# A state-space layer with routed experts on one core: own orders for the first and last bodies, other shares of the products, more PSUM banks at both ends

**Profiler page.** One profiled execution on the slowest core, in us unless ns is written; L12 is line 12 of the kernel. 1 busy time (PEld: TensorE's weight loads), 2 busy tenths in 40 slices (PEclk: granted clock), 3 DMA queues, 4 the chain that ended last, 5 costly groups with the idle time before them and its releaser, 6 DMA issues.

```text
span 1311.7 us, 21362 instructions
## 1 busy us (share of the span) xinstructions
PE 1190.0 (91%) x7104; PEld 1035.8 (79%) x7104; DVE 1131.2 (86%) x1959; ACT 1018.8 (78%) x2295; POOL 1136.0 (87%) x684
## 2 busy tenths in 40 slices
PE   2466789999999999999999999999999999998987
PEld 1344578889888989888898989888898889887876
DVE  1377879999999999999999999999999999998532
ACT  3477668888989798888989898888889887976332
POOL 6199998999999999999999999999999999999200
PEclk8667879999999999999999999999999999998979
DMA  7302213040402122040404122130404031210000
GB/s 252 129 17 82 65 32 107 9 146 1 146 9 92 63 67 89 25 130 9 138 9 127 28 90 65 57 98 10 145 1 146 9 112 35 86 61 9 9 8 9
DMA packets 36749, 89.31 MB, mean 68 GB/s; under 512 B 4416, under 2 KB 19232, under 8 KB 36512
## 3 DMA queue, kind: packets, MB, share of 16 engines
q1 hardware_dynamic: 35920, 86.83, 20.6%
q10 hardware_dynamic: 720, 1.13, 0.3%
HBM read 83.22 MB, written 4.72 MB: 67 GB/s over the span
## 4 chain that ended last, share of the span: by engine, by line
PE 35%; DVE 27%; POOL 16%; issue 11%; ACT 10%; SPq 1%; DMA 1%; DVEq 0%; POOLq 0%; ACTq 0%
DVE pr L1205 8%; POOL dbx L958 8%; POOL pr L968 7%; PE ups L551 6%; PE yT L427 6%; PE ops L590 6%; PE gps L551 5%; DVE dA L1205 4%; DVE hid L1156 3%; ACT dA L820 3%; PE work L480 3%; PE work L485 2%; DVE work L1030 2%; PE ups L540 2%; PE ups L427 2%
## 5 line engine op out<-in xcount | busy, mean ns | idle before, releaser
L958 POOL TENSOR_TENSOR dbx<-dx,Bb 128x1024 f32<-128x1024 f32 x256 | 609.8, 2382 | 29.2 <-DVE dx L1059 23.7
L968 POOL TENSOR_TENSOR pr<-pr,Cb 128x512 f32<-128x512 f32 x416 | 527.0, 1286 | 47.5 <-DVE pr L1205 47.2
L820 ACT ACTIVATE dA<-dlt,amat 128x256 f32<-128x256 f32 x1024 | 447.1, 474 | 99.0 <-DVE pr L1217 59.0
L1205 DVE TENSOR_TENSOR_SCAN pr<-dA,dbx 128x512 f32<-128x512 f32 x416 | 497.4, 1214 | 26.8 <-POOL dbx L958 20.8
L427 PE MATMUL yT<-idn,pr 128*128 128x128 f32 x2048 | 309.6, 282 | 32.0 <-POOL pr L968 30.0
L427 PEld LDWEIGHTS yT<-idn,pr 128*128 128x128 f32 x2048 | 252.2, 146 | 71.5 <-POOL pr L968 45.4
L590 PE MATMUL ops<-wdn,hT 128*128 128x256 f32 (+1 forms) x896 | 236.7, 382 | 0.0
L590 PEld LDWEIGHTS ops<-wdn,hT 128*128 128x128 f32 (+1 forms) x896 | 154.4, 191 | 11.1
L1156 DVE SCALAR_TENSOR_TENSOR hid<-ups,comb,hid 128x176 f32<-128x176 f32 (+1 forms) x288 | 108.9, 416 | 43.6 <-PE ups L551 41.9
L551 PE MATMUL ups<-wuh,x1Th 128*128 128x352 f32 x320 | 119.8, 374 | 23.0 <-ACT hT L866 11.0
L551 PE MATMUL gps<-wgh,x1Th 128*128 128x352 f32 x320 | 124.7, 390 | 3.9 <-DVE hid L1144 3.9
(11 more groups left out here) (119 smaller groups left out, 2002.5 us busy)
## 6 DMA issues: line engine op xcount, KB each, us to landing
Bb<-bc_scratch SPq DMA_DIRECT2D x64, 512.0 KB, 4.9
Cb<-bc_scratch SPq DMA_DIRECT2D x64, 512.0 KB, 4.1
xr<-resid_dram SPq DMA_DIRECT2D x16, 256.0 KB, 2.8
x<-resid_dram SPq DMA_DIRECT2D x16, 256.0 KB, 2.7
out_dram<-ob SPq DMA_DIRECT2D x16, 256.0 KB, 4.3
wdn<-w_down_dram SPq DMA_DIRECT2D x1, 1664.0 KB, 15.7
wxin<-w_xin_dram ACTq DMA_DIRECT2D x1, 1024.0 KB, 5.4
hid<-w_gate_dram SPq DMA_DIRECT2D x1, 880.0 KB, 6.2
```

The source lines that it names most:

```text
L820: ins = af(dA[m][:, n, :], dlt[:, par, j, :], ACT.Exp, scale=amat[:, j, ns:ns + 1])
L958: nc.gpsimd.tensor_tensor(dbx[:, c % DRING], dx[:, gpar, j, :].unsqueeze(1).broadcast_to([P, QUAD, L]), Bb[:, qd * QUAD:(qd + 1) * QUAD, : ...
L968: nc.gpsimd.tensor_tensor(pr[:, k % PR], pr[:, k % PR], Cb[:, n:n + 2, :], ALU.mult)\
L1205: nc.vector.tensor_tensor_scan(states, decays, dbx[:, c % DRING, n:n + 2, :].rearrange("p n t -> p (n t)"), 0.0, mul, add)\
```

**Old kernel.**

| | us |
|---|---|
| median of three runs | 1314.85 (1311.7 to 1315.0) |
| the profiled execution, its own time | 1313.97 |
| its span | 1311.7 |
| TensorE matmul busy | 1190.0 (91%) |
| VectorE busy | 1131.2 (86%) |
| GpSimd busy | 1136.0 (87%) |
| ScalarE busy | 1018.8 (78%) |
| the first scan starts | 65.59 |
| the last scan starts | 1222.8 |

**Computes.**

```python
x = resid * rsqrt(mean(resid * resid) + eps) * norm_w
skip, x = x @ W_skip.T, x @ W_in.T
x = silu(causal_conv4(x) + conv_b)
delta = softplus(x @ W_d1.T @ W_d2.T + b_d2)
Bt, Ct = x @ W_Bm.T, x @ W_Cm.T
h = exp(delta * A) * h + (delta * x) * Bt      # a scan over 256 tokens, 512 x 16 states
y = sum_n(h * Ct) + x * W_D
x1 = layernorm(resid + resid + (y * silu(skip)) @ W_out.T)
hidden = silu(x1 @ w_gate) * (x1 @ w_up) * combine   # 8 experts of 176 and a shared one of 352
out = layernorm(x1 + hidden @ w_down)
```

**Change tried.** Bodies -2, -1, 0, 1, 14, 15, 16 and 17 get lists of their own on TensorE, ScalarE and VectorE; the bodies between keep the list they had. In body 0 VectorE takes 16 of the 32 products by C, in bodies 1 and 15 it takes 12, elsewhere 6 as before. In body -1 the products use eight banks, those of the scan and of the GLU among them, and the first skip projection moves there from body 0. d1 and B, C get a bank and a semaphore each, in all bodies, and each half starts with its half of x. The halving of the convolution weights and of W_out moves to ScalarE, the exponential of A_log goes to a PSUM bank, and the last of the four weight splits is made by ScalarE and VectorE in bodies -1 and 0. The loads at the start are issued in another order and wxin in two halves. The last group's gate products alternate between gps and dA[0], its up products between dA[1] and yT, while ups keeps the transposed values.

```diff
-    def on_vector(k):
+    def on_vector(g, k):
+        if g.base == 0:
+            return k % 2 == 1
+        if g.base == 1:
+            return k % 8 in (2, 5, 7)
+        if g.base == NG - 1:
+            return k % 8 in (2, 5, 7)
         return k % 16 in (3, 9, 15)
...
-        gps = ps("gps", [P, CH])
+        gps = ps("gps", [P, 512])
...
         staged = (hid[:], slack[:, 0:FEAT], slack[:, FEAT:2 * FEAT],
-                  dbx[:].rearrange("p r n t -> p (r n t)")[:, 0:FEAT])
+                  hT[:].rearrange("p r m t -> p (r m t)")[:, 0:FEAT])
...
-            ("d1", 0, "P", 1, d1_read, 2, 2),
+            ("d1", 0, "P", 1, d1_read, 1, 1),
+            ("bc", 1, "P", 1, bc_read, 1, 1),
...
+        FIRST = {"in1": gps, "d1": yT, "d2_0": dA[0], "d2_1": dA[1], "sp0": work[1], "sp1": work[0],
+                 "in0": work[1], "xnT": work[0], "bc": work[0], "skip0": ops, "skip1": ups}
...
+        def gate_bank(gr, i):
+            return dA[0][:].rearrange("p n t -> p (n t)") if gr.base == NG - 1 and i % 2 else gps[:]
+        def up_bank(gr, i):
+            if gr.base < NG - 1:
+                return ups[:]
+            return yT[:].rearrange("p a t c -> p (a t c)") if i % 2 else dA[1][:].rearrange("p n t -> p (n t)")
...
-            def load_weights():
+            def load_first():
+                sp.dma_start(wxin[:, :, 0:E], w_xin[:, :, 0:E]).then_inc(wx_in, 16)
                 for dst, src in ((wd1, w_d1), (wbc, w_bc), (wd2, w_d2), (bd2, b_d2), (amat, a_log), (wdd, w_dd)):
                     sp.dma_start(dst[:], src).then_inc(w_in, 16)
-                for n in range(2 * KD):
-                    sp.dma_start(staged[n], (w_gate, w_up)[n // KD][:, n % KD, :]).then_inc(wgu_in[n], 16)
+                sp.dma_start(wxin[:, :, E:2 * E], w_xin[:, :, E:2 * E]).then_inc(wz_in, 16)
+                for n in range(KD):
+                    sp.dma_start(staged[n], w_gate[:, n, :]).then_inc(wgu_in[n], 16)
+            def load_rest():
+                for n in range(KD):
+                    sp.dma_start(staged[KD + n], w_up[:, n, :]).then_inc(wgu_in[KD + n], 16)
                 for dst, src in ((wout, w_out), (wrt, w_router), (lower, tri)):
...
                 def up(f, i):
-                    if i == 0:
+                    if f.base == NG - 1:
+                        if i == 0:
+                            pe.wait_ge(x1T_low, f.count(1, 1))
+                        if i >= 2:
+                            pe.wait_ge(h_done, f.count(STEPS, i - 1))
+                    elif i == 0:
...
+                special = {
+                    -1: [
+                        (0, "P", lambda: (xnorm_turn(), in_proj(0, 0))),
+                        (3, "P", lambda: in_proj(0, 1)),
+                        (6, "P", lambda: in_proj(1, 0)),
+                        (8, "P", lambda: in_proj(1, 1)),
+                        (15, "P", lambda: skip(q, 0, 0)),
+                        (17, "P", lambda: skip(q, 0, 1)),
+                        (22, "P", lambda: bc(0)),
+                        (23, "P", lambda: d1(0)),
+                        (25, "P", lambda: d1(1)),
+                        (27, "P", lambda: (bc(1), d2(0))),
+                        (29, "P", lambda: d2(1)),
+                    ],
...
+                work_of = special.get(g.base, steady)
...
+            act.wait_ge(prep, 1)
+            af(warm[:], eps[:], ACT.Sqrt).then_inc(prep_act, 1)
+            for dst, src in ((idn, ident), (normw, norm_w), (convw, conv_w), (convb, conv_b)):
                 act.dma_start(dst[:], src).then_inc(w0_in, 16)
...
+                    -1: [
+                        (0, "P", lambda: (halve_conv(), copy_xnT(0))),
+                        (3, "P", lambda: copy_xnT(1)),
+                        (4, "P", lambda: exp_alog()),
+                        (5, "P", lambda: (conv_copy(0), conv_scale(0, 0))),
...
+                        (8, "P", lambda: (conv_scale(1, 1), conv_sig(0))),
+                        (12, "R", lambda: mean_square(r, 0)),
...
```

More of the change, by code:

```diff
@@ L324, in build @@
         PLACE = {u[0]: i for i, u in enumerate(USES)}
[L326 to L330, removed]
+        USES_AT = {
+            -1: [
+                ("xnT", 0, "P", 1, xnT_done, 2, 2),
+                ("in0", 1, "P", 1, xa_done, 2, 1),
+                ("in1", 2, "P", 1, xa_done, 2, 2),
+                ("skip0", 3, "P", 1, sk_done, 2, 1),
+                ("bc", 0, "P", 1, bc_read, 1, 1),
+                ("d1", 5, "P", 1, d1_read, 1, 1),
+                ("sp0", 1, "P", 1, dlt_done, 2, 1),
+                ("d2_0", 6, "P", 1, d2_read, 8, 4),
+                ("sp1", 0, "P", 1, dlt_done, 2, 2),
+                ("d2_1", 7, "P", 1, d2_read, 8, 8),
+            ],
+            0: [
+                ("skip1", 4, "S", 0, sk_done, 2, 2),
+                ("xnT", 0, "P", 1, xnT_done, 2, 2),
+                ("in0", 1, "P", 1, xa_done, 2, 1),
+                ("in1", 1, "P", 1, xa_done, 2, 2),
+                ("d1", 0, "P", 1, d1_read, 1, 1),
+                ("d2_0", 0, "P", 1, d2_read, 8, 4),
+                ("bc", 1, "P", 1, bc_read, 1, 1),
+                ("yb0", 1, "S", 0, yg_done, J, 1),
+                ("d2_1", 1, "P", 1, d2_read, 8, 8),
+                ("sp0", 0, "P", 1, dlt_done, 2, 1),
+                ("yb1", 1, "S", 0, yg_done, J, 2),
+                ("sp1", 1, "P", 1, dlt_done, 2, 2),
+            ],
+            1: [
+                ("skip0", 0, "S", 0, sk_done, 2, 1),
+                ("skip1", 1, "S", 0, sk_done, 2, 2),
+                ("xnT", 0, "P", 1, xnT_done, 2, 2),
+                ("yb2", 0, "F", -1, yg_done, J, 3),
+                ("in0", 1, "P", 1, xa_done, 2, 1),
+                ("yb3", 0, "F", -1, yg_done, J, 4),
+                ("outp", 0, "F", -1, ln1_inv, 2, 2),
+                ("in1", 1, "P", 1, xa_done, 2, 2),
+                ("x1T", 0, "F", -1, x1T_low, 1, 1),
+                ("d1", 0, "P", 1, d1_read, 1, 1),
+                ("bc", 1, "P", 1, bc_read, 1, 1),
+                ("yb0", 1, "S", 0, yg_done, J, 1),
+                ("d2_0", 0, "P", 1, d2_read, 8, 4),
+                ("d2_1", 1, "P", 1, d2_read, 8, 8),
+                ("sp0", 0, "P", 1, dlt_done, 2, 1),
+                ("yb1", 1, "S", 0, yg_done, J, 2),
+                ("sp1", 1, "P", 1, dlt_done, 2, 2),
+            ],
+            NG - 2: [
+                ("skip0", 0, "S", 0, sk_done, 2, 1),
+                ("skip1", 1, "S", 0, sk_done, 2, 2),
+                ("xnT", 0, "P", 1, xnT_done, 2, 2),
+                ("yb2", 0, "F", -1, yg_done, J, 3),
+                ("in0", 1, "P", 1, xa_done, 2, 1),
+                ("yb3", 0, "F", -1, yg_done, J, 4),
+                ("outp", 0, "F", -1, ln1_inv, 2, 2),
+                ("in1", 1, "P", 1, xa_done, 2, 2),
+                ("x1T", 0, "F", -1, x1T_low, 1, 1),
+                ("d1", 0, "P", 1, d1_read, 1, 1),
+                ("bc", 1, "P", 1, bc_read, 1, 1),
+                ("yb0", 1, "S", 0, yg_done, J, 1),
+                ("d2_0", 0, "P", 1, d2_read, 8, 4),
+                ("d2_1", 1, "P", 1, d2_read, 8, 8),
+                ("sp0", 0, "P", 1, dlt_done, 2, 1),
+                ("yb1", 1, "S", 0, yg_done, J, 2),
+                ("sp1", 1, "P", 1, dlt_done, 2, 2),
+            ],
+            NG - 1: [
+                ("skip0", 0, "S", 0, sk_done, 2, 1),
+                ("skip1", 1, "S", 0, sk_done, 2, 2),
+                ("yb2", 0, "F", -1, yg_done, J, 3),
+                ("yb3", 0, "F", -1, yg_done, J, 4),
+                ("outp", 0, "F", -1, ln1_inv, 2, 2),
+                ("yb0", 1, "S", 0, yg_done, J, 1),
+                ("x1T", 0, "F", -1, x1T_low, 1, 1),
+                ("yb1", 1, "S", 0, yg_done, J, 2),
+                ("yb2", 0, "S", 0, yg_done, J, 3),
+            ],
+            NG: [
+                ("yb3", 0, "F", -1, yg_done, J, 4),
+                ("outp", 0, "F", -1, ln1_inv, 2, 2),
+                ("x1T", 0, "F", -1, x1T_low, 1, 1),
+            ],
+            NG + 1: [
+            ],
+        }
@@ new lines, in build, with bank @@
+        FIRST = {"in1": gps, "d1": yT, "d2_0": dA[0], "d2_1": dA[1], "sp0": work[1], "sp1": work[0],
+                 "in0": work[1], "xnT": work[0], "bc": work[0], "skip0": ops, "skip1": ups}
+        FLAT = {"d1": "p a t c -> p (a t c)", "d2_0": "p n t -> p (n t)", "d2_1": "p n t -> p (n t)",
+                "skip0": "p t d -> p (t d)"}
+        def bank(name, gr):
+            if gr.base == 0 and name in FIRST:
+                return FIRST[name][:].rearrange(FLAT[name]) if name in FLAT else FIRST[name][:]
+            return work[USES[PLACE[name]][1]][:]
@@ L338, in stages, with uses @@
                            if 0 <= m < NG)
+        def uses(n):
+            return USES_AT.get(n, USES)
         def last_reader(name, g):
-            i, body = PLACE[name], g
+            body, order = g.base, uses(g.base)
+            i = [u[0] for u in order].index(name)
+            mine = order[i][1]
             while True:
```

(66 more changed lines are left out.)

890 lines of the change are left out of this document (780 added, 110 removed).

**Predicted.** The prediction saw one chain of waits bounding the start, GpSimd the bodies, TensorE the last body, and TensorE waiting in turn with gating the tail. Gains 21 + 7 + 4 + 2 + 8 = 42 us gave 1273 us, range 1259 to 1289.

**Effect.** Change in run time: -4.1%.

The changed kernel took 1258.82 us, the median of four executions (1257.98 to 1261.0), beside 1313.28 us for the kernel before on the same chip (1311.28 to 1315.0): a ratio of 0.9593, with a 95% interval of 0.958 to 0.9607. It gained 54.5 us where 42 were forecast.

The account below looks back on a forecast made before the run.

Parts of the forecast that it names:

- The tail was said to gain 8 us: After the last scan: TensorE waits in turn with the gating; two banks let gate and up run ahead, 8 us.
- The last scanning body was said to gain 2 us: Last body with scans: TensorE is busy 47.44 of 50 us, so only 2 us were taken there.
- The stretch before the first scan was said to gain 21 us: Before the first scan: the kernel waits along one chain; rows, bank, d1 with B, C, and constants give 21 us.
- The 6 us for the second group's rows: Before the first scan: ScalarE stood 9.88 us for these rows; putting its early work ahead of them gains 6 us.
- The 7 us for the second bank: Before the first scan: the input projection's second half stood 11.99 us for a shared bank; own banks gain 7 us.
- the 5 and 3 us: Before the first scan: 5 us for d1 and B, C, 3 us for taking the constants off the chain.
- The first two bodies were said to gain 7 and 4 us: Bodies 0 and 1: GpSimd sets the pace; moving products to VectorE gains 7 us and 4 us.
- the discount for VectorE: First two bodies: VectorE carries more, so only 7 of 12.9 us and 4 of 7.7 us were taken.
- The price of GpSimd: In the bodies: 16 products of 2382 ns and 26 of 1286 ns on GpSimd make 71.6 us.
- The way to the other side: New fixed orders add waits, longer VectorE turns delay decays: gains eaten, 5 us more, 1320 us; slower given 0.04.

**Why the direction held and the parts did not.**

The change gained 54.5 us, where the prediction had 42 in a range from 1259 to 1289 us; the measured 1258.8 lies just under that range. The main causes of the measured outcome, each undone by itself: second PSUM banks for the last GLU (16.4 us of the trace, 15.9 of the median, 1274.7 us without them); loads ordered so that the second group's rows go ahead of the last weights (7.8 us at the first scan, 1268.6 us without it); products moved from GpSimd to VectorE in the first two scanning bodies (5.2 us of the two together, 1263.6 us without them) and in the last one (5.2 us, 1267.0 us without them); and a bank of its own for the second half of the input projection, with the lists that use it (3.8 us, 1263.2 us without it). If these add, they are 38 of the 55.5 us between the two traces; the rest no run isolates. A stretch that an edit leaves alone differs by 2 to 3 us between most traces, so each figure is good to that; the medians with each one undone all lie clear of the changed kernel's 1258.0 to 1261.0 us.

**The tail was said to gain 8 us, and gained 16.5.** The mechanism was right: TensorE waited in turn with the gating, and with one gate bank and one up bank put back the tail returned from 71.2 to 87.6 us. The size was wrong. The prediction named the low clock of the tail, 0.77 in the 20 us that its figure came from, but its 8 us are only about what TensorE's idle time gave back, 7.7. The matmuls were busy 8.8 us less as well, for nearly the same number of them (73.68 to 64.90). Some 5 of these, an estimate, are the clock's: after the waits before, it stood at 0.50 for 13.65 us, where a matmul of 352 columns took 0.49 us and the next started after 0.29, against 0.32 and 0.16 at 1.00. What makes up the rest is not isolated. The lists alone gained nothing there: with one bank the tail took 87.7 us with the old list and 87.6 with the changed ones. What they add to the banks is open, as the banks did not run with the old lists.

**The last scanning body was said to gain 2 us because TensorE was busy 47.44 of 50, and gained 6.1.** That step failed: GpSimd was busy 49.81 of the same 50, and it set the pace. With six products on VectorE instead of twelve, the body went from 62.1 back to 67.3 us, GpSimd busy 65.8 of them; the last 1.0 us to the 68.3 before is not isolated. Matmuls that are queued behind each other, busy 95% of a stretch, were not the bound where another engine showed 99.6%.

**The stretch before the first scan was said to gain 21 us, and gained 24.0, but for other reasons.** That the sum came near is luck: one of its terms was too small and another too large. The 6 us for the second group's rows were put down to ScalarE's list, which takes other work first. With ScalarE's early waits put back, the first scan came only 0.8 us later, no more than between traces with the same start. With the order of the loads put back, it came 7.8 us later in spite of the new list; with both, 11.4. Before, SyncE's queue stood 9.48 us on the last weight load and issued the rows behind it at 18.08 us; now they are issued at 8.23. So the loads carried this term, and the list adds some 3.6 us only when the rows are late. The 7 us for the second bank were 3.8: of the 11.99 us that the second half of the projection stood for its bank, from 18.7 to 30.7 us, the first 6.1 ran while ScalarE still stood for the rows, until 24.8, so the two waits were not to be had twice. Of the other 8.8 us (24.0 - 11.4 - 3.8, if these add) the traces show parts, the decay matrix out of the way and d1 starting with half of x, but no run isolates them; the 5 and 3 us forecast for them are neither shown nor refuted.

**The first two bodies were said to gain 7 and 4 us, and gained 5.5 and 2.7.** That GpSimd paced the first is right: with six products on VectorE there and in the second, it went from 64.2 to 70.5 us. With sixteen, VectorE fills it, 61.9 of 64.2, so the discount for VectorE should have been larger. For the second body the reason is not borne out: it took 72.1 us with six products and 73.2 with twelve, so its products show no gain, though they were undone only together with the first body's. What its 2.7 us come from is open; TensorE's granted clock in it rose from 0.82 to 0.89, and to 0.90 with six products.

**The price of GpSimd was a little high.** Adding its mean durations gave 71.6 us for the first body before, which took 69.7 as a whole, with GpSimd busy 67.2 of them. In its timeline the starts lie closer than the durations: the dt*x*B product at 82.41 us takes 2.37, and the next instruction starts at 84.71. The Trainium skill, "Perfetto Trace Analysis", section "GPSIMD Instruction", advises to time this engine by the spacing of starts, not by the reported duration; this trace agrees, 2.30 against 2.37 us.

**The way to the other side, new lists that stand behind a wait, did not come.** One such wait shows, 2.56 us of ScalarE for the last up weights ahead of the first scan, in a stretch that became 24.0 us shorter all the same. The bodies with new lists are all shorter than before, but for body 14 (72.56 to 72.85 us); with the old order and single banks at the end the kernel took 1282.1 us, and start and end added up, 32 and 23 us.

**What to carry to other kernels.**

When TensorE waits between pieces, price the waits and the clock: ending them gives back the idle time and, if the granted clock of the stretch was under 1.00, what the slow matmuls took too; here some 5 us beside 7.7 of idle time. A PSUM bank that another stage has done with, here the scan's at the end, can serve as the second buffer. Two waits that overlap in time are priced once. Where a load is waited for, look first at when it was issued and what stood in the issuing queue ahead of it, and only then at the list of the engine that waits. And move work off the engine with the highest busy share of the very stretch, as far as the next fullest engine allows: sixteen of 32 products filled VectorE.

**What the hardware showed besides.**

Issuing one small load, the last 96 KB of wdn, held SyncE's queue for 8.3 to 10.4 us in all ten kernels, while the loads ahead of it took 0.4 to 1.0 us, but for three of 1.25, 1.29 and 1.84; the runs don't show why.

The same instructions of the first body took about 64.2 us in some traces and 65.5 in others, with TensorE's granted clock at 0.69 and at 0.66; the second body mostly followed with 73.2 to 73.4 and 74.6 to 75.1. Two kernels that changed only the end showed the longer times in their first two bodies. By such differences two traces lie some 3 us apart in places that no edit touched, and so the stretches, cut in one trace, are the better measure of a local edit here.
